# Score operands of a Taylor attention stage stacked through DRAM for pairs of row tiles, and key products on GpSimd

**Profiler page.** The page is one execution under the profiler, slowest core; times in us unless marked ns, Lnnn a source line. Parts: engine busy times, 40 slices in busy tenths (PEclk is TensorE's granted clock), DMA queues, the critical chain, the costliest instruction groups (busy, mean ns, idle before and its releaser), DMA issues. The chain is left out here.

```text
span 1962.6 us, 54465 instructions; the slowest of 8 cores (1924.1 to 1962.6 us)
## 1 busy us (share of the span) xinstructions
PE 1726.5 (88%) x23708; PEld 1276.9 (65%) x23708; DVE 1564.6 (80%) x2557; ACT 900.6 (46%) x1402; POOL 400.2 (20%) x354
## 2 busy tenths in 40 slices
PE   6999999999999999677878889998584999999977
PEld 4777787888787877577777777776571333333433
DVE  6988888888887877699999848778576579999927
ACT  5444444444444442323222265453461467777761
POOL 2000000000000000378787615342200000000000
PEclk9999999999999999789999999998795579999988
DMA  4000000000000000300000000000046122223000
GB/s 142 3 3 14 13 13 14 17 13 16 13 6 3 3 3 4 92 1 1 1 1 1 1 20 1 0 1 1 22 172 145 21 42 42 42 49 55 2 2 11
DMA packets 33085, 49.22 MB, mean 25 GB/s; under 512 B 6712, under 2 KB 24768, under 8 KB 31296
## 3 DMA queue, kind: packets, MB, share of 16 engines
q1 hardware_dynamic: 32560, 44.85, 9.6%
q10 hardware_dynamic: 288, 0.89, 0.2%
HBM read 33.13 MB, written 12.32 MB: 23 GB/s over the span
## 5 line engine op out<-in xcount | busy, mean ns | idle before, releaser
L1984 DVE TENSOR_REDUCE soft_pm<-soft_ring 128x1 f32<-128x1024 f32 x256 | 310.4, 1222 | 64.6 <-PE soft_ring L2038 62.4
L1973 ACT ACTIVATE soft_pk<-soft_ring 128x1024 f32<-128x1024 f32 x256 | 260.2, 1025 | 145.4 <-PE soft_ring L2048 145.2
L538 ACT ACTIVATE tay_pk<-tay_sc 128x1024 f32<-128x1024 f32 x64 | 65.7, 1026 | 270.7 <-PE tay_ob L110 269.0
L2074 PE MATMUL soft_acc<-soft_pk,x_V 128*32 128x256 f32 x2048 | 175.6, 423 | 2.1 <-ACT soft_pk L1973 0.9
L530 ACT ACTIVATE tay_qaT<-tay_ring 128x512 f32<-128x512 f32 x128 | 74.7, 601 | 104.2 <-PE tay_ring L613 104.2
L101 PE MATMUL ffn_y<-f_wdT_high,ffn_hqT_high 128*128 128x256 f32 x192 | 67.4, 351 | 47.7 <-DVE ffn_hqT_rest L1028 47.1
L2048 PE MATMUL soft_ring<-soft_q,soft_k 50*128 50x512 f32 x384 | 101.7, 527 | 0.7
L356 DVE TENSOR_TENSOR tay_qbT_own_rest<-tay_qbT,tay_qbT_own_high 32x512 fp32r<-32x512 f32 x128 | 87.4, 683 | 17.4 <-ACT tay_qbT_own_high L517 16.1
L2038 PE MATMUL soft_ring<-soft_k,soft_q 48*128 48x512 f32 x384 | 95.8, 498 | 5.8 <-ACT soft_pk L1973 4.2
L746 POOL TENSOR_TENSOR tay_piece<-tay_piece,tay_inv 128x256 f32<-128x256 f32 (+1 forms) x18 | 11.0, 610 | 421.2 <-DVE tay_inv L742 421.2
L2074 PEld LDWEIGHTS soft_acc<-soft_pk,x_V 128*32 128x32 f32 x2048 | 43.6, 112 | 81.5 <-issue 70.8
(11 more groups left out here) (462 smaller groups left out, 5198.2 us busy)
## 6 DMA issues: line engine op xcount, KB each, us to landing
soft_k<-k SPq DMA_DIRECT2D x72, 128.0 KB, 4.0
k<-pj_parts SPq DMA_DIRECT2D x16, 512.0 KB, 3.2
x_X<-in_x SPq DMA_DIRECT2D x3, 1024.0 KB, 15.7
soft_q<-q SPq DMA_DIRECT2D x93, 32.0 KB, 3.7
quantized<-tay_piece SPq DMA_DIRECT2D x18, 128.0 KB, 1.7
ffn_quant<-quantized SPq DMA_DIRECT2D x6, 384.0 KB, 5.5
x_k<-k SPq DMA_DIRECT2D x18, 128.0 KB, 3.9
x_we<-in_We SPq DMA_DIRECT2D x2, 1024.0 KB
```

What stands on the lines that cost most here:

```text
L538: act.activation(pk[:, half, :, :], sc[:, :, :], ACT.Square, bias=1.0).then_inc(squared, 1)
L1973: act.activation(pk[:, t % 2, 2 * half:2 * half + 2, :], ring[:, SLOT["sc", t, half], :, :], ACT.Exp).then_inc(exp_done, 1)
L1984: dve.tensor_reduce(pm[h % 2][:, qt, kb:kb + 1], ring[:, SLOT["max", h, qt, kb], :, :], axis=AX.XY, op=ALU.max).then_inc(max_done, 1)
L2074: last = pe.matmul(acc[CG * j:CG * j + CG, QUERIES[part]], g.V[:, tile, h, :], pk[:, t % 2, j, QUERIES[part]], start=s == 0 and part == 0, ...
```

**Timings so far.**

| what | before |
|---|---|
| time, median of 3 runs | 1960.8 us (1950.93 to 1968.33) |
| profiled execution, its time and span | 1964.3 us, 1962.6 us |
| TensorE / VectorE / ScalarE / GpSimd busy over the span | 88% / 80% / 46% / 20% |
| first stage, about | 0 to 770 us |
| busy in 300 to 500 us: TensorE, VectorE, ScalarE, GpSimd | 193.55, 172.03, 90.59, 15.46 us |
| granted TensorE clock in that stretch, share of full | 1.00 |
| within one turn: projection of y, outputs of half the heads | 3.2 us, 2.9 us |
| a store of 128 KB (quantized weights), median from issue to landing | 1.7 us |
| mean of one copy of 128x512, of 128x256, of the square of 128x1024 (ScalarE) | 0.60, 0.38, 1.03 us |

**Task.**

```python
x = x + taylor_attention(layernorm(x), Wq, Wk, Wv, Wo)      # first stage, 4096 x 256
x = x + fp4_ffn(layernorm(x), w_gate, w_up, w_down)
x = x + state_space(layernorm(x), ...)
x = x + softmax_attention_and_experts(layernorm(x), ...)

def taylor_exp(x):                     # f = 16, so 1 + 16 + 256 features
    x2 = (x[..., :, None] * x[..., None, :]).reshape(*x.shape[:-1], f * f) / r2
    return jnp.concatenate([ones, x / rrd, x2 / rd], axis=-1)

# 16 heads of 16 features, values of 64; chunks of 128 rows
def step(carry, xs):
    S, z = carry
    qi, ki, vi = xs                    # qi, ki through taylor_exp
    attn = jnp.einsum('bhid,bhjd->bhij', qi, ki) * mask
    num = jnp.einsum('bhij,bhje->bhie', attn, vi) + jnp.einsum('bhid,bhde->bhie', qi, S)
    den = attn.sum(-1) + jnp.einsum('bhid,bhd->bhi', qi, z)
    yi = num / (den[..., None] + EPS)
    S = S + jnp.einsum('bhjd,bhje->bhde', ki, vi)
    z = z + ki.sum(2)
```

**Patch.** A second path for the scores replaces the zero-padded queries. ScalarE copies the projected queries and keys, halved, to `flat`; TensorE transposes that into 4 blocks of 128 features (8 heads each), ScalarE takes the high part and VectorE the rest. SyncE stores these to DRAM (4 stores, 512 KB) and loads them as `stack` (8 loads, 768 KB, in rows of 512 bytes), where each head has 48 rows: high, high and rest of the query, against high, rest and high of the key. The even heads stand in rows 0 to 47 and the odd ones in rows 64 to 111, so one product of 48 rows by 128 columns makes a head's scores, and two heads use different row tiles. The quadratic products of the keys are made by GpSimd. SyncE and GpSimd interleave the weight quantization with their new work, turn by turn. The order of a turn changes too: the projection of y and the new transposes now come ahead of the outputs.

```diff
+    KC = H * F // P
+    ROW_TILES, HALF_ROWS = 2, 64
+    Q_HIGH, K_REST, Q_REST, K_HIGH = range(4)
+    STORES, LOADS = 4, 4 * ROW_TILES
...
-        qbT_own = Halves(st, "qbT_own", [P, NG, G, P])
-        kbT = Halves(st, "kbT", [P, NG, P])
+        flat = st.sb("flat", [P, 2, KC, P])
+        compact = Halves(st, "compact", [P, 2, KC, P])
+        stack = st.sb("stack", [P, 2, H // 2, P], F32R)
...
-        TURN = [("sc", 1, 0), ("xT", 3, 0), ("out", 0, 0), ("p", -1, 0), ("jn", 0, 0), ("a", 1, 0), ("sc", 1, 1),
-                ("a", 1, 1), ("out", 0, 1), ("jn", 0, 1), ("a", 1, 2), ("bk", 2, 0), ("a", 1, 3), ("bq", 2, 0),
+        TURN = [("sc", 1, 0), ("xT", 3, 0), ("p", -1, 0), ("c", 2, 0), ("out", 0, 0), ("jn", 0, 0), ("a", 1, 0),
+                ("sc", 1, 1), ("a", 1, 1), ("out", 0, 1), ("jn", 0, 1), ("a", 1, 2), ("a", 1, 3), ("bq", 2, 0),
                 ("jn", 0, 2), ("qk", 3, 0), ("v", 3, 0), ("yT", 0, 0), ("v", 3, 1), ("yT", 0, 1)]
+        TURN = [("sc", 1, 0), ("xT", 3, 0), ("p", -1, 0), ("c", 2, 0), ("out", 0, 0), ("jn", 0, 0), ("a", 1, 0),
+                ("sc", 1, 1), ("a", 1, 1), ("out", 0, 1), ("jn", 0, 1), ("a", 1, 2), ("a", 1, 3), ("bq", 2, 0),
...
-                transfers(sp)
+
+                def stack_up(n):
+                    b = pieces_of_qk[n % 2]
+
+                    def store(which, half, t):
+                        rows = b[which * H * F:(which + 1) * H * F].rearrange("(c p) t -> p c t", p=P)
+                        sp.dma_start(rows, t[:, half, :, :].bitcast(F32)).then_inc(compact_out, 16)
+
+                    def fetch(r, s, first, count, to):
+                        row = r * HALF_ROWS + s * F
+                        rows = b[first * H * F:(first + count) * H * F].rearrange("(q r f) t -> r f q t", r=2, f=F)
+                        sp.dma_start(to[row:row + F].bitcast(F32), rows[r]).then_inc(stack_in, 16)
+                    sp.wait_ge(c_moved, n + 1)
+                    if n >= 2:
+                        sp.wait_ge(stack_in, 16 * LOADS * (n - 1))
+                    store(Q_HIGH, 0, compact.high)
+                    store(K_HIGH, 1, compact.high)
+                    sp.wait_ge(c_rest, n + 1)
+                    store(Q_REST, 0, compact.rest)
+                    store(K_REST, 1, compact.rest)
+                    sp.wait_ge(compact_out, 16 * STORES * (n + 1))
+                    if n >= 1:
+                        sp.wait_ge(sc_ready, 2 * n)
+                    both = stack[:, :, :, :].rearrange("p w h t -> p (w h) t")
+                    for r in range(ROW_TILES):
+                        fetch(r, 0, Q_HIGH, 1, stack[:, 0, :, :])
+                        fetch(r, 0, K_HIGH, 1, stack[:, 1, :, :])
+                        fetch(r, 1, Q_HIGH, 2, both)
+                        fetch(r, 2, Q_REST, 2, both)
+
+                for i in range(-3, NT + 1):
+                    if 0 <= i + 2 < NT:
+                        stack_up(i + 2)
+                    store_piece(sp, i - TURNS - 1)
+                    load_piece(sp, i - TURNS)
...
-                normalize_and_finish(pool)
+
+                def key_products(n):
+                    pool.wait_ge(qk_moved, n + 1)
+                    if n == 0:
+                        pool.wait_ge(w_rest, 2)
+                    if n >= 2:
+                        pool.wait_ge(jn_ready, NJ * (n - 1))
+                    pool.tensor_tensor(ka[n % 2][:, :, :].rearrange("p h (d i) -> p h d i", i=F),
+                                       lin[n % 3][:, 1, :, 0:F].unsqueeze(2).to_broadcast([P, H, F // 2, F]),
+                                       windows(lin[n % 3], 1), ALU.mult).then_inc(ka_done, 1)
+
+                for i in range(-3, NT + 1):
+                    if 0 <= i + 1 < NT:
+                        key_products(i + 1)
+                    normalize_piece(pool, i - TURNS - 1)
+                    finish_piece(pool, i - TURNS - 1)
...
-                def rest_of_queries(n):
-                    for i in range(G):
-                        dve.wait_ge(*((q_part, n * (G - 1) + i + 1) if i < G - 1 else (q_moved, n + 1)))
-                        r = slice(i * W, i * W + W)
-                        last = dve.tensor_tensor(qbT_own.rest[r, :, i, :], qbT[n % 2][r, :, :],
-                                                 qbT_own.high[r, :, i, :].bitcast(F32), ALU.subtract)
-                    last.then_inc(q_rest, 1)
-
-                def rest_of_keys(n):
-                    dve.wait_ge(k_moved, n + 1)
-                    new = ring[:, BANK["bk", n, 0], :].rearrange("p (j t) -> p j t", t=P)
-                    dve.scalar_tensor_tensor(kbT.rest[:, :, :], new, count[:, 2:3], kbT.high[:, :, :].bitcast(F32),
-                                             ALU.mult, ALU.subtract).then_inc(k_rest, 1)
+                def rest_of_compact(n):
+                    dve.wait_ge(c_moved, n + 1)
+                    if n >= 1:
+                        dve.wait_ge(compact_out, 16 * STORES * n)
+                    dve.tensor_tensor(compact.rest[:, :, :, :],
+                                      ring[:, BANK["c", n, 0], :].rearrange("p (w c t) -> p w c t", w=2, c=KC),
+                                      compact.high[:, :, :, :].bitcast(F32), ALU.subtract).then_inc(c_rest, 1)
...
-                def products(n, part):
-                    t, out, done = lin[n % 3], (qa, ka[n % 2])[part], (qa_done, ka_done)[part]
-                    if n >= 1 and part == 0:
+                def products(n):
+                    if n >= 1:
                         dve.wait_ge(a_ready, NG * n)
-                    if n >= 2 and part == 1:
-                        dve.wait_ge(jn_ready, NJ * (n - 1))
-                    dve.tensor_tensor(out[:, :, :].rearrange("p h (d i) -> p h d i", i=F),
-                                      t[:, part, :, 0:F].unsqueeze(2).to_broadcast([P, H, F // 2, F]),
-                                      windows(t, part), ALU.mult).then_inc(done, 1)
+                    dve.tensor_tensor(qa[:, :, :].rearrange("p h (d i) -> p h d i", i=F),
+                                      lin[n % 3][:, 0, :, 0:F].unsqueeze(2).to_broadcast([P, H, F // 2, F]),
+                                      windows(lin[n % 3], 0), ALU.mult).then_inc(qa_done, 1)
...
-                STEPS = [(products, 1, (0,)), (products, 1, (1,)), (rest_of_x, 3, ()), (scale, 0, (0,)), (add, -1, ()),
-                         (keep_causal, 1, (0,)), (add_state, 0, (0,)), (norm, 4, ()), (scale, 0, (1,)),
-                         (keep_causal, 1, (1,)), (add_state, 0, (1,)), (rest_of_keys, 2, ()), (rest_of_queries, 2, ()),
-                         (add_state, 0, (2,)), (last_products, 3, ()), (rest_of_y, 0, (0,)),
-                         (rest_of_y, 0, (1,))]
+                STEPS = [(products, 1, ()), (rest_of_x, 3, ()), (add, -1, ()), (rest_of_compact, 2, ()),
+                         (scale, 0, (0,)), (keep_causal, 1, (0,)), (add_state, 0, (0,)), (norm, 4, ()),
+                         (scale, 0, (1,)), (keep_causal, 1, (1,)), (add_state, 0, (1,)), (add_state, 0, (2,)),
+                         (last_products, 3, ()), (rest_of_y, 0, (0,)), (rest_of_y, 0, (1,))]
...
+                        act.wait_ge(c_ready, n)
+                    act.activation(flat[:, :, :, :].rearrange("p w c t -> p (w c t)"), ring[:, BANK["qk", n, 0], :],
+                                   ACT.Copy, scale=0.5).then_inc(flat_moved, 1)
...
+                    act.activation(qbT[n % 2][:, :, :], ring[:, BANK["bq", n, 0], :].rearrange("p (j t) -> p j t", t=P),
+                                   ACT.Copy).then_inc(q_moved, 1)
+
+                def compact_high(n):
+                    act.wait_ge(c_ready, n + 1)
                     if n >= 1:
-                        act.wait_ge(sc_ready, 2 * n)
-                    new = ring[:, BANK["bq", n, 0], :].rearrange("p (j t) -> p j t", t=P)
-                    act.activation(qbT[n % 2][:, :, :], new, ACT.Copy)
-
-                    for i in range(G):
-                        r = slice(i * W, i * W + W)
-                        act.activation(qbT_own.high[r, :, i, :], new[r, :, :], ACT.Copy
-                                       ).then_inc(q_part if i < G - 1 else q_moved, 1)
-
-                def turned_keys(n):
-                    act.wait_ge(bk_ready, n + 1)
-
-                    act.activation(kbT.high[:, :, :], ring[:, BANK["bk", n, 0], :].rearrange("p (j t) -> p j t", t=P),
-                                   ACT.Copy, scale=count[:, 2:3]).then_inc(k_moved, 1)
+                        act.wait_ge(compact_out, 16 * STORES * n)
+                    act.activation(compact.high[:, :, :, :],
+                                   ring[:, BANK["c", n, 0], :].rearrange("p (w c t) -> p w c t", w=2, c=KC), ACT.Copy
+                                   ).then_inc(c_moved, 1)
...
-                def turn_b(kind, n):
-                    to = bank(kind, n, 0)
+                def turn_queries(n, part):
+                    to = bank("bq", n, 0)
```

(90 more changed lines are left out.)

**Effect.** The edit cost 4.7% of the run time.

The kernel became slower: 2070.91 us, median of 4 runs (2049.76 to 2104.43), against 1964.57 us for the kernel before in the same comparison (median of 4, 1950.93 to 1969.63). The ratio is 1.0469, 95% interval 1.0395 to 1.0544; it leaves out runs in which one die ran at a lower clock, which the medians contain. The profiled execution took 2049.76 us and its slowest core spanned 2048.1 us, 85.5 us more than the 1962.6 us before.

What follows compares the result with a forecast made beforehand. The prediction took TensorE to bound the first stage's turn of 23.56 us. Its shorter scores, less a 0.5 us wait, net about 1.2 us a turn, 38 us over 32 turns; it expected 1928 us, between 1900 and 1992.

Steps and rivals of the forecast that it cites:

- TensorE sets the turn: First stage, 32 turns of one row-tile: TensorE, busy 193.55 of 200 us, sets the turn of 23.56 us; VectorE is second.
- the short scores save 1.5 to 2.2 us of it: TensorE, each turn: loses two product groups, together 3.3 us, and gains sixteen 128-column products, 1.1 to 1.8 us.
- A wait of 0.5 us before the projection: TensorE, each turn: the projection, now before the outputs, may wait some 0.5 us for VectorE; net gain about 1.2 us.
- The sum itself: First stage: a net gain of about 1.2 us a turn, 38 us over the stage, giving 1928 us expected.
- Five microseconds less work for VectorE, off the path: VectorE, each turn: loses query rests, key products and a key rest, gains one subtraction; 5 us less, off the path.
- GpSimd takes 4 to 6 us for the key products: GpSimd, each turn: takes the key products, perhaps 4 to 6 us in a turn of 22, with time left.
- The loop through DRAM: Scores' stores and loads, each turn: 20.6 us against a TensorE turn of about 22.3, under 2 us to spare.
- The strongest way to a slower kernel: Eight loads need 4 us more and scores wait: turn 24.6 us, kernel about 1995; slower by over 1% had chance 0.28.

**Why the prediction was wrong.**

The forecast was 1928 us, between 1900 and 1992; the kernel takes 2070.91 us, 1.0469 times what it took before. The main cause is the new order of the turn, with TensorE's projection of y ahead of the first half of the outputs: with the outputs back ahead of the projection, VectorE's scaling of them back ahead of its addition, and everything else of the change kept, the new transposes ahead of the outputs too, the kernel took 1950.95 us, 0.9982 (0.9933 to 1.0030) of the kernel before. The chain is: the outputs come late; ScalarE's square must wait for them, and its x copy stands behind the square; VectorE's rest of x waits for the copy, and the scaling of the outputs stands behind that rest; TensorE waits for the rest of x and for the scaled outputs, and runs at half clock for a while after. The steady turn went from 23.99 to 26.57 us. In the kernel with outputs first it was 23.04, and the 3.53 us between these two are made up as follows (idle and busy time of TensorE in 100 to 700 us, divided by the 22.6 turns of the changed kernel and the 26.0 of the other):

```
wait for the scaled outputs              28.3/22.6 - 0           1.25 us
wait for the rest of x                   18.4/22.6 - 0           0.81
wait for the rest of y (projection)      13.7/22.6 - 0           0.61
wait for the state update                18.3/22.6 - 13.9/26.0   0.28
TensorE busy in a turn: 22.70 - 21.70                            1.00
idle without a releaser in the outputs   0.0 - 10.9/26.0        -0.42
```

The busy time of 22.70 us is 512.61/600 of 26.57 (windows view, 100 to 700 us), and 21.70 is 565.04/600 of 23.04. The same instructions are busy a microsecond longer, and that goes with the granted clock of 0.95 to 0.96 against 1.00: with VectorE's scaling of the outputs moved ahead of the rest of x, and nothing else changed, the clock was 1.00 and the busy time 21.74 us a turn (529.55/600 of 24.63).

The points of the forecast:

- TensorE sets the turn, and the short scores save 1.5 to 2.2 us of it: right by the length of the two groups, 0.66 us each instead of 1.64, so 1.96 us. By TensorE's busy time it is less: that falls by 1.25 us a turn (22.95, which is 574.11/600 of 23.99, to 21.70) where no clock is lost. What makes the difference was not taken apart.
- A wait of 0.5 us before the projection is all that the new order costs, so 1.2 us a turn are gained in all: this is the step that failed. The one wait that it priced was right (0.61 us). It left out what stands behind the outputs in the lists of the other two engines. TensorE's waits for the scaled outputs and for the rest of x, 2.06 us together, and 1.0 us of lower clock are 3.06 of the 3.53 us that lie between a gain of 0.95 us a turn, which the kernel with outputs first does show, and the loss of 2.58.
- The sum itself: 38 us less than the 1960.8 us before would be 1922.8, and nothing in the forecast gives the 5 us up to 1928. Its turn of 23.56 us was a single one; the mean of 24 turns is 23.99.
- Five microseconds less work for VectorE, off the path: nearly right as work. Its busy time per turn went from 20.6 us (172.03/200 of 23.99) to 16.8; 0.9 us of what is missing is a product of 128x256 that took 425 ns and now, beside GpSimd's products, 1347. But an engine with less work can still be late: it stood idle 5.77 us in front of the rest of x with the scaling behind it in its list. Putting the scaling ahead of the rest of x, and nothing else, took the turn from 26.57 to 24.63 us and the ratio to 1.0195.
- GpSimd takes 4 to 6 us for the key products and has the time: 3.9 us, at the low end, and it has the time. With the key products back on VectorE the ratio was 1.0488, no better.
- The loop through DRAM takes 20.6 us of a turn of 22.3 and fits with under 2 us to spare: in the changed kernel it holds nothing up in the steady turn, but that turn is longer. The last load is there some 22.8 us after the start of the turn (396.30 to 419.1), 2.2 us later than forecast, so by this estimate it would not have fitted into 22.3 us. The price of the issues was too low: the eight take 4.77 us together and not 2.6. With the scaling first, in a turn of 24.63 us, TensorE waits for the stack twice in 600 us, 0.9 us in all. With the outputs first the compact copies come earlier, and the last load is there some 20.6 us after the start of the turn (406.01, to 417.18 + 5.07 + 4.4 = 426.65), in a turn of 23.04. With the stores and loads left out for all tiles but the first, the turn was 26.54 us and the ratio 1.0469, the same as in the changed kernel.
- The strongest way to a slower kernel was named as late loads, with 1995 us. The kernel is slower, by more, and not for that reason: from 100 to 700 us TensorE never waits for the stack on the slowest core.
- One cost was not in the sum at all: the start and the end of the stage, where the round trip is not covered:

```profile
39.19 1.12 PE L676 MATMUL tay_sc<-tay_stack 48*128 48x128 f32 x8 [5.89 <-DMA tay_stack<-pieces_of_qk]
...
54.42 0.99 PE L676 MATMUL tay_sc<-tay_stack 48*128 48x128 f32 x8 [2.67 <-DMA tay_stack<-pieces_of_qk]
...
839.34 0.85 PE L676 MATMUL tay_sc<-tay_stack 48*128 48x128 f32 x8 [3.42 <-DMA tay_stack<-pieces_of_qk]
```

These are TensorE's waits for the stack in the kernel after, 12.0 us together, for the first two tiles and the last. The fourth set of query products starts at 103.97 us against 90.41 before, 13.6 us later, and the last of the 32 at 838.4 against 760.8, 77.6 later; so of the 86 us that the stage is longer, 13.6 lie at its start, 64 in the 28 turns and 8 at its end. The two waits at the start are 8.6 of the 13.6 us; the other 5 stay open. In the kernel with outputs first the fourth set starts at 106.60 us, 16.2 later than before, and the 28 turns behind it (22.92 us each against 23.94) win 28.6 back, so that the last set starts 12.4 us earlier, at 748.4. Since the interval of its ratio reaches past 1, no gain is shown.

That the order is the cause is shown by undoing it. How the loss divides is less sharp: with ScalarE's copies moved ahead of the square, the waits for the outputs and the rest of x went away, but idle time without a releaser rose from 7.7 to 24.4 us in 600, and the turn was 24.87 us, not the 22.7 expected of this move. What that idle time is stays open. The new order alone, put into the kernel before, costs only 1.06 us a turn, and less than half of that is in the waits named here. So the order does its full harm only together with the rest of the change. Whether the longer scores cover part of the delay there, or the other bank, or the missing compact rest, was not tested by itself.

**What to carry to other kernels.**

When work moves in the list of one in-order engine, follow for each engine what stands behind the moved result in its own list, not only what needs it: here a square that had to wait for the outputs carried an x copy, a subtraction and the release of two PSUM banks with it. Shorter work on the bottleneck engine may also take away the time that covered other engines' latencies, so a step that was hidden before has to be priced again; here that part is argued, not shown. A sum of steady turns leaves out the start and the end of the pipeline, here some 22 of 86 us. In a software pipeline, let the engine that sets the pace do its independent work (here a projection of 3.0 us) right behind the result that the others have to treat, and not ahead of it.

**What the runs showed of the hardware.**

- Short waits were enough for TensorE's clock to fall: behind waits of 1.13 and 1.41 us in one turn the granted clock was 0.52 and 0.55, the level of 1.2 GHz. In the kernel with the scaling first, which keeps the first of these waits and not the second, it was 1.00 in the stretch of 300 to 500 us. The length of one wait does not settle it: with the new order alone in the kernel before, idle stretches of up to 1.8 us stood in the same 200 us, and it was 1.00.
- GpSimd and VectorE got in each other's way. VectorE's product of 128x256 took 425 ns by itself and 1347 ns on average when GpSimd's key products ran; the one of 128x2048 that began 0.3 us behind a GpSimd product took 5.96 us (31.97 to 37.93) instead of 2.28, and ended 2.15 us after GpSimd's (31.67 + 4.11 = 35.78), so it ran behind it rather than beside it. The Trainium skill ("SBUF — State Buffer", "SBUF: two separate sides") describes an exclusive lock on a port pair shared by the two engines, which a VectorE operation with two SBUF inputs also takes against a GpSimd operation that reads SBUF; by that rule, the trace agrees. VectorE's state update of 32x260, which reads a PSUM operand, took 483 ns with and without GpSimd beside it.
- A DMA issue on SyncE took 0.33 us for a copy of the weight quantization in the kernel before, 0.45 us for a store of the compact tile, and 0.44 us in the median for a load of the stack in rows of 512 bytes. The longest of these 256 loads took 2.06 us to issue, and the eight of the turn shown 4.77 us together, 1.3 us more than eight times the median.
